# Third layer of a four-layer graph network: another order of the inner-layer blocks and output halves on TensorE

**Profiler page.** One profiled execution on the slowest core, in us unless ns is written; L12 is line 12 of the kernel. 1 busy time (PEld: TensorE's weight loads), 2 busy tenths in 40 slices (PEclk: granted clock), 3 DMA queues, 4 the chain that ended last, 5 costly groups with the idle time before them and its releaser, 6 DMA issues. The chain is left out here.

```text
span 4519.6 us, 38613 instructions
## 1 busy us (share of the span) xinstructions
PE 2330.4 (52%) x9656; PEld 1491.6 (33%) x9656; DVE 2981.2 (66%) x3975; ACT 955.7 (21%) x1485; POOL 3346.6 (74%) x3131
## 2 busy tenths in 40 slices
PE   6740167766777830000533332068883676767663
PEld 6730144444555520000533332023221443434431
DVE  9986477776888846666311111068884899999995
ACT  0002122212555521111000000045552111111110
POOL 7777777774777757776688888877773777777776
PEclk9975555555899965555555555589996877777776
DMA  1025444442444432222122222255552111111110
GB/s 31 14 67 158 102 97 101 97 96 70 163 164 161 149 100 70 68 68 67 15 6 6 6 6 6 5 162 174 179 181 74 30 27 32 30 28 29 30 30 9
DMA packets 353504, 328.33 MB, mean 73 GB/s; under 512 B 228075, under 2 KB 300342, under 8 KB 352076
## 3 DMA queue, kind: packets, MB, share of 16 engines
q1 hardware_dynamic: 84640, 230.35, 14.3%
q0 software_dynamic: 143616, 45.45, 10.7%
q10 hardware_dynamic: 125024, 50.06, 4.9%
HBM read 170.38 MB, written 156.58 MB: 72 GB/s over the span
## 5 line engine op out<-in xcount | busy, mean ns | idle before, releaser
L549 POOL DMA_INDIRECT ring<-x_table,pos x784 | 777.6, 992 | 347.6 <-issue 243.6
L1489 POOL DMA_INDIRECT sum_table<-e_add_rows,e_add_idx x392 | 612.7, 1563 | 119.7 <-issue 117.8
L2077 PE MATMUL g_pX<-w,g_h_T 128*128 128x512 f32 x784 | 444.1, 717 | 159.4 <-DVEq L1931 159.3
L1895 POOL DMA_INDIRECT out_x<-g_out_rows,end_index x392 | 412.7, 1053 | 122.5 <-issue 119.2
L549 POOL DMA_INDIRECT ring<-h_table,src x392 | 406.1, 1036 | 129.9 <-issue 123.9
L549 POOL DMA_INDIRECT ring<-g_table,pos x392 | 376.6, 961 | 160.7 <-issue 124.2
L549 POOL DMA_INDIRECT ring<-con_table,pos x372 | 384.0, 1032 | 144.6 <-issue 112.7
L348 POOL DMA_INDIRECT x_dst<-in_x,dst x392 | 373.3, 952 | 130.9 <-issue 130.6
L1795 PE MATMUL f_pH<-f_T,w2in 128*128 128x448 f32 x672 | 307.5, 598 | 217.8 <-DVE f_T L1662 217.8
L1544 PE MATMUL e_pS<-e_values,e_equal 128*128 128x18 f32 x784 | 169.8, 379 | 383.8 <-DVEq L1518 318.7
L168 ACT ACTIVATE norm_sq<-norm_xc 128x896 f32<-128x896 f32 x168 | 157.0, 949 | 843.9 <-DVE norm_xc L141 658.3
(11 more groups left out here) (349 smaller groups left out, 5073.2 us busy)
## 6 DMA issues: line engine op xcount, KB each, us to landing
f_sums<-sum_table ACTq DMA_DIRECT2D x126, 238.0 KB
sum_table<-c_zero SPq DMA_DIRECT2D x39, 715.0 KB
rows_near<-con_table SPq DMA_DIRECT2D x1536, 0.1 KB
g_table<-c_g SPq DMA_DIRECT2D x42, 448.0 KB, 2.7
rows_near<-con_table ACTq DMA_DIRECT2D x1024, 0.1 KB
h_table<-a_xp SPq DMA_DIRECT2D x28, 560.0 KB, 3.4
a_x<-in_x SPq DMA_DIRECT2D x28, 448.0 KB, 5.9
b_h_node<-h_table ACTq DMA_DIRECT2D x28, 448.0 KB, 5.1
```

The lines of the kernel that those rows point to most:

```text
L549: pool.indirect_dma_start(out=ring[:, t, :], out_offset=None, in_=table, in_offset=bass.IndirectOffsetOnAxis(ap=idx[:, c * C + t:c * C + t ...
L1489: pool.indirect_dma_start(out=g.sums[b], out_offset=bass.IndirectOffsetOnAxis(ap=aidx[:, c % 2, t:t + 1], axis=0), in_=add[:, c % 2, t, :] ...
L1895: pool.indirect_dma_start(out=g.out, out_offset=bass.IndirectOffsetOnAxis(ap=g.endI[:, n:n + 1], axis=0), in_=out[:, c % 2, t, :], in_offs ...
L2077: last = nc.tensor.matmul(pX[d % 2][:, j * 512:(j + 1) * 512], tsb[:, 0, quad], g.w3[:, (2 * d + j) % 4, :], start=True, stop=True)
```

**Timings so far.**

| | before |
|---|---|
| median of 3 runs | 4531.26 us (4530.95 to 4535.24) |
| profiled execution | 4521.31 us, span 4519.6 us |
| third layer's blocks on TensorE | 2962.0 to 3443.3 us of the span |
| 3100 to 3300 us: busy | PE 160.12, DVE 164.67, ACT 108.51, POOL 154.85 us |
| the same: granted clock, DMA share | 0.93, 0.57 |

**Reference program.**

```python
combined = jnp.concatenate([radial, agg], axis=1)   # 16 + 16 features
h = jax.nn.relu(combined @ W1 + b1)                 # 32 -> 128
out = h @ W2 + b2                                   # 128 -> 32
...
x = x + out
```

**Patch.** TensorE makes blocks 3 to 7 of a job ahead of its first output half, and blocks 0 to 2 of the next job between the two halves. Before, these were 2 to 5 ahead of the first half, and 6, 7 and the next job's 0 and 1 between them. ScalarE's and VectorE's programs are unchanged.

```diff
             def step(j, more=True, carry=None):
-                hidden(j, range(2, 6))
+                hidden(j, range(3, 8))
                 if j:
                     pe.wait_ge(out_sb, j)
                 out(j, 0)
-                hidden(j, range(6, 8))
                 if carry is not None:
                     cr.turn(pe, carry, run[:, :, C - 1])
                 if more:
-                    hidden(j + 1, range(2))
+                    hidden(j + 1, range(3))
                 out(j, 1).then_inc(out_done, 1)
                 if carry is not None:
                     cr.turn_back(pe, carry)
 
-            hidden(0, range(2))
+            hidden(0, range(3))
             for c in range(EC):
                 j = 3 * c
                 if c + 1 < EC:
...
                     cr.turn_back(pe, c)
-                    hidden(j + 2, range(2))
+                    hidden(j + 2, range(3))
                 step(j + 2, more=j + 3 < J)
```

**Outcome.** New time over old: 1.0072, so slower.

| | before | changed |
|---|---|---|
| median | 4532.41 us (4 runs, 4530.95 to 4535.24) | 4562.56 us (4 runs, 4562.15 to 4567.45) |
| ratio, 95% interval | 1 | 1.0072 (1.0058 to 1.0085) |
| profiled execution | 4521.31 us | 4562.59 us |
| ahead of 2960 us: PE busy | 1273.07 us | 1271.17 us |
| 3100 to 3300 us: DVE busy, granted clock | 164.67 us, 0.93 | 152.03 us, 0.88 |

The changed order is slower by 0.72%, about 30 us. The profiled execution of before, 4521.31 us, was shorter than all four timed ones, so the two traces stand 41 us apart; 37.6 us of that lie inside the third layer: from the first to the last running sum it was 457.85 us before (2967.48 to 3425.33) and is 495.43 us now (2968.55 to 3463.98). VectorE does the same work (busy 396.5 us in the layer before, 397.1 now); it is busy for less of each 200 us because it waits more.

A forecast was written before the change was run, and what follows sets the result against it. The prediction took VectorE to set the pace, with TensorE's replies inside its two waits. Carry wait +10 us, output's wait +13 us and about 1 us back at the end sum to +22 us: 4554 us, range 4543 to 4576.

The forecast's parts named there:

- That both waits grow, and that nothing takes it up: VectorE's waits for the carry and for the second node job's output both contain the moved block; neither loop has slack.
- A third block adds 0.8 us to the carry wait, 10 us in all: Between the turn of the running sums and the turn back: VectorE's 2.14 us become 2.9, 13 x 0.8 = 10 us.
- The carry wait stays at full clock, with the fall of the clock as a tail: TensorE's pause ahead of the turn grows from 2.18 towards 3.2 us; if the clock falls, 1 to 2 us more per round.
- A third block adds 0.8 to 1.2 us to the output's wait, 13 us in all: After the edge job's transpose, where the eviction already ended 0.58 us too late for VectorE: 13 x 1.0 = 13 us.
- Neither wait has slack, so the block comes through whole in both: Both closed loops, carry and second node job's output, pass the block's full cost on: 10 us and 13 us.
- Elsewhere the regrouping only uses slack: Outside VectorE's two waits, the changed order of blocks was to cost nothing.
- One microsecond back at the end: Last round: the last output half no longer stands behind blocks 6 and 7, giving about 1 us back.
- The rival, that unbroken runs of blocks would save more than the added block costs: TensorE's pauses in both loops: 13 x 1.5 us saved against half the cost, 4522 us; faster by over 0.2%: chance 0.07.

**Why the prediction was right on the side and short on the size.**

The main cause: one more inner-layer block on TensorE, moved ahead of the second output half, stands inside the only two places of a round where VectorE, which sets the pace, waits on TensorE's work: for the carry that comes back, and for the output of the second node job. That block alone, moved with nothing else changed, gave the whole loss (ratio 1.0074). Making blocks 6 and 7 ahead of the first output half, alone, gave 1.0015. At full clock the block costs some 10 us, all of it in the wait for the carry. The other two thirds of the 30 us come from the clock of 1.2 GHz at which TensorE often works behind its pauses: with matmuls that nothing reads put into these pauses the clock stayed at 1.00, and the two orders took 0.9994 and 0.9971 of the kernel before, 0.23% apart instead of 0.72%.

- **That both waits grow, and that nothing takes it up: right.** In the two traces the wait for the carry went from 33.1 to 51.8 us and the wait for the outputs from 28.7 to 46.3, together 36.3 us, where the layer grew by 37.6 us from its first running sum to its last.
- **A third block adds 0.8 us to the carry wait, 10 us in all: right at full clock.** The wait was 2.14 us before and 2.89 after in rounds at full clock, and kept at full clock the two orders differ by 9.7 us in this wait.
- **The carry wait stays at full clock, with the fall of the clock as a tail: wrong.** The sum counted 10 us for this wait and left the fall to the top of the range. It is what happened: long waits, of 4.2 us and more, in 9 of 13 rounds, where before 3 of 13 were long (3.78 us). The wait grew by 18.7 us, 8.9 more than the block's 9.8. The rounds of before with a 3.78 us wait were already in the trace, but the sum was read from one round with 2.14 us.
- **A third block adds 0.8 to 1.2 us to the output's wait, 13 us in all: undersized.** It added 1.55 us a round (0.86 to 2.41), 20 us. The estimate was read from one round in which four matmuls behind that pause took 2.52 us. That was a mild round: the 13 rounds averaged 3.07 us, and in 7 of them they took 3.35 us, with the clock at 0.50 from 3223.1 to 3226.4 us in the one at 3223. At that clock a block costs 1.5 us (six matmuls 4.85, four 3.35) and not 0.8 to 1.2. In the changed kernel the pause was 4.8 us instead of 3.86, and the six matmuls ran wholly at half clock (4.85 us) in 11 of 13 rounds, 4.75 us on average, 1.68 more than the four. That the longer pause is what made these rounds more frequent is not shown.
- **Neither wait has slack, so the block comes through whole in both: right for the carry, for the output only at the low clock.** Kept at full clock, neither order waited for the output in its steady rounds, so there the block cost nothing. The whole output term, which the sum took mostly as the block's work, is an effect of the clock.
- **Elsewhere the regrouping only uses slack: nearly, not quite.** With blocks 6 and 7 alone moved the kernel lost 0.15%, and its carry waits took 46.0 us for 33.1.
- **One microsecond back at the end: right in kind.** The last round's waits for outputs fell from 16.3 to 14.1 us, the very last one from 11.66 to 10.53, and it was 10.66 with blocks 6 and 7 alone moved.
- **The rival, that unbroken runs of blocks would save more than the added block costs: did not occur.** It counted on pauses of about 0.7 us between the kinds of matmul, two fewer per round. The traces have one such wait for ScalarE per round, 0.4 to 0.8 us before and 0.5 to 0.6 after. TensorE did reach the turn earlier, but only to wait longer for VectorE there (2.9 instead of 2.2 us).

The Trainium skill, "TensorE: Matmul & The Clock Gate", section "HAM oscillation — how this bites in real kernels", describes such a loop, there with waits for DMA: a wait between groups of matmuls throttles the array, and the next group starts cold, in every iteration. The trace agrees ahead of the edge job, where the clock was 0.50 behind the pause of 4.8 us, and it was 1.00 over 200 us once the pauses were filled. In the carry's stretch it was so in 9 rounds of 13 and not in each.

What stays open: what decides, round by round, whether the clock falls ahead of the carry's stretch. The length of the last pause alone doesn't: with pauses of 2.98 and 2.92 us one round ran its six matmuls in 2.47 us and another in 3.92, and with the third block put back behind the output half in the second node job's step alone the pause shrank to 1.6 to 2.5 us while 7 of 13 rounds stayed long. Ahead of the edge job it doesn't either: behind the same 3.86 us of the kernel before, four matmuls took from 2.43 to 3.35 us. Each kernel was traced in one execution only, so how much the share of low-clock rounds varies between executions is open too. The same page, in its section "What's actually happening", says that the window over which activity is judged runs freely and isn't reset by the start of a kernel; rounds that differ at an equal pause fit that, and no run here tests it.

**What to carry to other kernels.**

Where the engine that sets the pace waits for another one, list what stands between the request and the answer on that other engine, and put nothing there that can follow the answer; filling the idle time of the helper is worth nothing if the filler stands ahead of a reply. Price such a block at the clock that the helper has behind its pause, and take the wait from all rounds and not from one: here one and the same wait had two sizes, and the share of rounds with the large one moved as much time as the block. If the helper idles in every round, run both orders with harmless matmuls in the pauses as well: what is left of their difference is not clock.

**What the runs showed of the hardware that was not expected.**

Matmuls that nothing reads, put into the pauses of the kernel before, made it faster, which the prediction had nothing of: fourteen of 128x256 per round, ratio 0.9971 (0.9959 to 0.9984), with TensorE busy 189 of 200 us at a granted clock of 1.00, where it had been busy 160 at 0.93.

The two waits act on each other through the pauses, but not in the way that was expected. Taking the block out of the carry wait shortened the pause ahead of the edge job from 4.8 to 4.06 us and took 6.8 us off the output's wait as well. Taking it out of the output's wait shortened the pause at the turn by about a microsecond and left the carry wait at 49.4 us, against 51.8.
